# The last two node chunks of a graph layer, as four halves with a PSUM bank for each step

## The diff under test

The late chunks are cut into four halves of 256 columns. The first product of halves 0 to 3 goes to the banks `ps_h0`, `ps_h1`, `ps_a`, `ps_g`, the second to `ps_w0`, `ps_w1`, `ps_h0`, `ps_h1`, the projection to the two banks of `ps_pair`, `ps_a` and `ps_g`. The waits that guarded two alternating banks are gone. A chunk is stored once both of its halves are copied. The four filler products behind the last first product (`keep_turning(FILL_CHUNK)`) are gone; the 14 at a layer's start (`FILL_FIRST`) stay, and wait for the copies of the last projection. `late_halves` is common code; the branch for unsorted edges now holds chunks 0 to 2 alone. Counters of the steps count 7 a layer (`STEPS`) instead of 5 where they count products, clamps, exponentials and softplus. Not shown: the same renumbering in the early chunks and in the three last layers, and `chunks_behind_edges` on ScalarE and VectorE.

```diff
@@ -71,6 +71,9 @@
 
 EARLY_AT = [3, 5, 6]
 EARLY = len(EARLY_AT)
+HALF = CH // 2
+NLATE = 2 * (NCH - EARLY)
+STEPS = EARLY + NLATE
...
@@ -312,6 +315,7 @@
             ("n_prod1", "n_clamp", "n_exp", "n_act", "n_ssp", "n_prod2"))
         turned, staged, rest_done = sem("turned"), sem("staged"), sem("rest_done")
         out_prod, out_copied = sem("out_prod"), sem("out_copied")
+        half_h, half_proj, half_copied = sem("half_h"), sem("half_proj"), sem("half_copied")
         x_in, h_kept = sem("x_in"), sem("h_kept")
         h_done, agg_clear, z_done = sem("h_done"), sem("agg_clear"), sem("z_done")
         centring_set = sem("centring_set")
@@ -416,6 +420,15 @@
 
         def col(t, c):
             return t[:, c * CH:(c + 1) * CH]
+
+        def half_of(t, i):
+            return t[:, i % 2, i // 2 * HALF:(i // 2 + 1) * HALF]
+
+        half_first, half_second, half_rows = ([t[:, 0:HALF] for t in banks] for banks in
+                                              (ps_h + ps_turn, ps_w + ps_h, ps_t + ps_turn))
+
+        def late_col(t, i):
+            return t[:, EARLY * CH + i * HALF:EARLY * CH + (i + 1) * HALF]
...
-            def late_chunks(layer, first):
-
+            def edges_ended(layer):
+
+                pe.wait_ge(node_w_in, layer * 16 + 16)
                 pe.wait_ge(picked_done, (layer + 1) * (K * (NIT * J)) + PRIME)
-                pe.wait_ge(node_w_in, layer * 16 + 16)
                 pe.wait_ge(add_done[(U - 1) % M], (layer + 1) * (K * (NIT * J)) + PRIME)
-                for c in range(first, NCH + 2):
-                    if c < NCH:
-                        if c >= first + 2:
-                            pe.wait_ge(n_ssp, layer * NCH + c - 1)
+
+            def chunks_behind_edges(layer):
+
+                edges_ended(layer)
+                for c in range(EARLY + 2):
+                    if c < EARLY:
+                        if c >= 2:
+                            pe.wait_ge(n_ssp, layer * STEPS + c - 1)
                         pe.matmul(ps_h[c % 2][:, :], node_w[:, NW_CW2:NW_CW2 + F], col(aggT, c),
                                   start=True, stop=True).then_inc(n_prod1, 1)
-                        if c == NCH - 1:
-                            keep_turning(FILL_CHUNK)
                     d = c - 1
-                    if first <= d < NCH:
-                        pe.wait_ge(n_ssp, layer * NCH + d + 1)
-                        if d >= first + 2:
+                    if 0 <= d < EARLY:
+                        pe.wait_ge(n_ssp, layer * STEPS + d + 1)
+                        if d >= 2:
                             pe.wait_ge(h_done, layer * NCH + d - 1)
                         pe.matmul(ps_w[d % 2][:, :], node_w[:, NW_LIN:NW_LIN + F], hid[:, d % 2, :],
                                   start=True, stop=True).then_inc(n_prod2, 1)
                     d = c - 2
-                    if d >= first:
+                    if d >= 0:
                         pe.wait_ge(h_done, layer * NCH + d + 1)
                         project(d, d, node_w[:, NW_NEXT:NW_NEXT + F], layer * NCH + NCH + d + 1)
+
+            def project_half(layer, i):
+
+                c, half = EARLY + i // 2, i % 2
+                pe.wait_ge(half_h, layer * NLATE + i + 1)
+                if i < 2:
+                    pe.wait_ge(proj_copied, layer * NCH + NCH + EARLY + 2)
+                for j in range(HALF // P):
+                    first = c * CH + half * HALF + j * P
+                    mm = pe.matmul(half_rows[i][:, j * P:(j + 1) * P], hT[:, first:first + P],
+                                   node_w[:, NW_NEXT:NW_NEXT + F], start=True, stop=True)
+                mm.then_inc(proj_done if half else half_proj, 1)
+
+            def late_halves(layer):
+
+                edges_ended(layer)
+                pe.wait_ge(n_ssp, layer * STEPS + EARLY)
+                pe.wait_ge(h_done, layer * NCH + EARLY)
+                for i in range(NLATE + 2):
+                    if i < NLATE:
+                        pe.matmul(half_first[i], node_w[:, NW_CW2:NW_CW2 + F], late_col(aggT, i),
+                                  start=True, stop=True).then_inc(n_prod1, 1)
+                    d = i - 1
+                    if 0 <= d < NLATE:
+                        pe.wait_ge(n_ssp, layer * STEPS + EARLY + d + 1)
+                        pe.matmul(half_second[d], node_w[:, NW_LIN:NW_LIN + F], half_of(hid, d),
+                                  start=True, stop=True).then_inc(n_prod2, 1)
+                    if i >= 2:
+                        project_half(layer, i - 2)
...
@@ -764,6 +808,7 @@
                                     second_product(uses, it, i - 2, layer)
                                 if i == 1:
                                     with pe.If(k * NIT + it < 1):
+                                        pe.wait_ge(proj_copied, layer * NCH + NCH + 2)
                                         keep_turning(FILL_FIRST)
...
+            def keep_half(layer, i, next_half):
+
+                c = EARLY + i // 2
+                if i % 2 == 0:
+                    act.wait_ge(half_proj, layer * (NLATE // 2) + i // 2 + 1)
+                    act.copy(stage[:, c, 0:HALF], half_rows[i]).then_inc(half_copied, 1)
+                else:
+                    act.wait_ge(half_copied, layer * (NLATE // 2) + i // 2 + 1)
+                    act.wait_ge(proj_done, layer * NCH + NCH + c + 1)
+                    act.copy(stage[:, c, HALF:CH], half_rows[i]).then_inc(proj_copied, 1)
+                    store(stage[:, c, :], c, layer * NCH + NCH + c + 1, next_half)
+
+            def late_halves(layer, next_half):
+
+                for i in range(NLATE + 2):
+                    if i < NLATE:
+                        act.wait_ge(n_clamp, layer * STEPS + EARLY + i + 1)
+                        act.activation(half_of(xc, i), half_of(xc, i), ACT.Exp).then_inc(n_exp, 1)
+                        act.wait_ge(n_exp, layer * STEPS + EARLY + i + 1)
+                        act.activation(half_of(lg, i), half_of(xc, i), ACT.Ln, bias=half_col[:, :], scale=0.5
+                                       ).then_inc(n_act, 1)
+                    if i >= 2:
+                        keep_half(layer, i - 2, next_half)
...
                                     seed(uses, u - 1)
                     uses = Uses(act, layer * (K * NIT) + k * NIT + (NIT - 1))
                     seed(uses, U - 1)
-                with act.If(load_early(act, NIT - 1) > 0):
-                    late_chunks(layer, EARLY, next_half)
-                with act.Else():
-                    late_chunks(layer, 0, next_half)
+                with act.If(load_early(act, NIT - 1) < 1):
+                    chunks_behind_edges(layer, next_half)
+                late_halves(layer, next_half)
...
+
+            def late_halves(layer):
+
+                for i in range(NLATE + 2):
+                    if i < NLATE:
+                        dve.wait_ge(n_prod1, layer * STEPS + EARLY + i + 1)
+                        dve.tensor_scalar(half_of(xc, i), half_first[i], node_w[:, NW_CB2:NW_CB2 + 1],
+                                          XCLAMP, ALU.add, ALU.min).then_inc(n_clamp, 1)
+                    if 1 <= i <= NLATE:
+                        d = i - 1
+                        dve.wait_ge(n_act, layer * STEPS + EARLY + d + 1)
+                        dve.scalar_tensor_tensor(out=half_of(hid, d), in0=half_first[d], scalar=cb2_ln2[:, :],
+                                                 in1=half_of(lg, d), op0=ALU.add, op1=ALU.max).then_inc(n_ssp, 1)
+                    if i >= 2:
+                        d = i - 2
+                        h = late_col(hT, d)
+                        dve.wait_ge(n_prod2, layer * STEPS + EARLY + d + 1)
+                        dve.scalar_tensor_tensor(out=h, in0=half_second[d], scalar=node_w[:, NW_LB:NW_LB + 1], in1=h,
+                                                 op0=ALU.add, op1=ALU.add).then_inc(half_h, 1)
+                dve.wait_ge(half_h, layer * NLATE + NLATE)
+                dve.sem_inc(h_done, NCH - EARLY)
+                dve.sem_inc(h_kept, NCH - EARLY)
```

More of the change, by code:

```diff
@@ L786, in _ @@
                                 with pe.If(early_step > 0):
-                                    chunk_prod2(layer * NCH + load_early(pe, it, 1))
+                                    chunk_prod2(layer * STEPS + load_early(pe, it, 1))
                     uses = Uses(pe, layer * (K * NIT) + k * NIT + (NIT - 1))
@@ L792, in _ @@
                         aggregate(uses, i - 4)
[L793 to L796, removed]
+                with pe.If(load_early(pe, NIT - 1) < 1):
+                    chunks_behind_edges(layer)
+                late_halves(layer)
             def centre(r, c):
@@ L842, in gin_prod1 @@
                 if c >= 2:
-                    pe.wait_ge(n_act, (g + L0) * NCH + c - 1)
+                    pe.wait_ge(n_act, g * NCH + L0 * STEPS + c - 1)
                 pe.matmul(ps_h[c % 2][:, :], gin_w[:, GW_W1:GW_W1 + F], xc[:, c % 2, :],
@@ L847, in gin_prod2 @@
```

(49 more changed lines are left out.)

## What the kernel has to compute

```python
def ssp(x):
    return jax.nn.softplus(x) - LOG2
...
for l in range(L):                       # L = 6, N = 2500 nodes, H = F = 128, 82500 edges
    W = ssp(edge_attr @ mlp_w1[l] + mlp_b1[l]) @ mlp_w2[l] + mlp_b2[l]
    W = W * C[:, None]
    xf = h @ conv_w1[l]
    msg = xf[src] * W
    agg = jax.ops.segment_sum(msg, dst, num_segments=N)
    x2 = agg @ conv_w2[l] + conv_b2[l]
    h = h + (ssp(x2) @ lin_w[l] + lin_b[l])
...
for l in range(W1.shape[0]):             # 3 layers, on x after a layer norm
    agg = jax.ops.segment_sum(h[src], dst, num_segments=n)
    z = (1.0 + eps[l]) * h + agg
    hid = jnp.maximum(z @ W1[l] + b1[l], 0.0)
    h = hid @ W2[l] + b2[l]
```

## Where the time went without the edit

| | |
|---|---|
| time, median of 3 runs | 4609.14 us (4601.07 to 4612.91) |
| the profiled execution | 4614.31 us, span 4612.0 us, mean granted clock 0.934 |
| TensorE, products | 4009.8 us busy, 87% of the span |
| TensorE, weight loads | 3026.0 us, 66% |
| GpSimd | 3037.9 us, 66% |
| VectorE | 3019.5 us, 65% |
| ScalarE | 2157.0 us, 47% |
| longest lines of the chain that ended last | gathers L567 34%, first product L758 7%, second product L657 7%, window product L672 7% |

### Profiler output for the unedited kernel

The page is one execution under the profiler, slowest core; times in us unless marked ns, Lnnn a source line. Parts: engine busy times, 40 slices in busy tenths (PEclk is TensorE's granted clock), DMA queues, the critical chain, the costliest instruction groups (busy, mean ns, idle before and its releaser), DMA issues.

```text
span 4612.0 us, 88769 instructions
## 1 busy us (share of the span) xinstructions
PE 4009.8 (87%) x24401; PEld 3026.0 (66%) x24684; DVE 3019.5 (65%) x8088; ACT 2157.0 (47%) x3585; POOL 3037.9 (66%) x3160
## 2 busy tenths in 40 slices
PE   1068999998999999999999999999999999999898
PEld 0056777766777767777767677667777677777544
DVE  5035777777777767777777777767777677777412
ACT  0024555545555545555545555455555455555312
POOL 4735777757777757777757777677777577777100
PEclk6589999999999999999999999999999999999999
DMA  5166444434444444444444444444444444444100
GB/s 204 41 196 179 133 132 130 134 112 144 131 129 131 130 124 132 134 133 129 130 129 133 130 132 133 116 143 130 134 131 131 122 133 132 130 131 131 43 1 12
DMA packets 341103, 574.94 MB, mean 125 GB/s; under 512 B 95082, under 2 KB 133428, under 8 KB 339124
## 3 DMA queue, kind: packets, MB, share of 16 engines
q1 hardware_dynamic: 218700, 357.07, 25.0%
q0 software_dynamic: 100160, 203.51, 16.7%
q10 hardware_dynamic: 21928, 11.64, 0.9%
HBM read 524.00 MB, written 47.93 MB: 124 GB/s over the span
## 4 chain that ended last, share of the span: by engine, by line
POOL 37%; PE 35%; issue 15%; DVE 5%; DMA 3%; DVEq 2%; ACT 1%; SPq 0%; POOLq 0%; ACTq 0%
POOL rows L567 34%; PE ps_h L758 7%; PE ps_w L657 7%; PE ps_a L672 7%; PE ps_pair L871 4%; POOL permuted L542 3%; PE ps_a L669 2%; PE ps_a L646 2%; PE ps_pair L684 2%; DMA hid<-permuted 1%; DVE aggT L1365 1%; DMA counts<-in_rec 1%; DVEq L334 1%; PE ps_pair L686 1%; PE ps_w L632 1%
## 5 line engine op out<-in xcount | busy, mean ns | idle before, releaser
L567 POOL DMA_INDIRECT rows<-node_table,src_all x2982 | 2863.8, 960 | 1050.6 <-issue 1042.4
L657 PEld LDWEIGHTS ps_w<-edge_w,hid 128*128 128x128 f32 x8064 | 1082.7, 199 | 442.5 <-issue 442.3
L1036 ACT ACTIVATE xc<-ps_h 128x512 f32<-128x512 f32 x1008 | 602.5, 598 | 1272.1 <-PE ps_h L758 1256.5
L657 PE MATMUL ps_w<-edge_w,hid 128*128 128x128 f32 x8064 | 1115.6, 283 | 42.5 <-ACT ps_w L1001 42.1
L758 PE MATMUL ps_h<-buffers,edge_w 112*128 112x512 f32 x2016 | 1136.0, 647 | 10.6 <-issue 5.9
L1527 DVE SCALAR_TENSOR_TENSOR hid<-xc,ps_h 128x512 f32<-128x512 f32 x1008 | 689.7, 684 | 456.3 <-PE ps_w L657 286.1
L672 PE MATMUL ps_a<-hot,ex_msg 128*128 128x32 f32 x6048 | 802.2, 277 | 122.5 <-DVE aggT L1372 61.5
L672 PEld LDWEIGHTS ps_a<-hot,ex_msg 128*128 128x128 f32 x6048 | 739.5, 193 | 161.6 <-issue 150.2
L1001 ACT COPY ps_w<-seed_rows 128x512 f32<-128x512 f32 x1008 | 589.7, 585 | 367.3 <-DVE ex_msg L1384 359.4
L1038 ACT ACTIVATE xc<-xc,half_col 128x512 f32<-128x512 f32 x1008 | 727.5, 722 | 33.0
L1384 DVE TENSOR_TENSOR ex_msg<-ps_w,rows 128x512 f32<-128x512 f32 x756 | 517.2, 684 | 119.4 <-DMA rows<-node_table,src_all 110.9
(11 more groups left out here) (229 smaller groups left out, 2891.9 us busy)
## 6 DMA issues: line engine op xcount, KB each, us to landing
buffers<-in_attr SPq DMA_DIRECT2D x756, 224.0 KB
buffers<-src_select SPq DMA_DIRECT2D x252, 256.0 KB
buffers<-attr_permuted SPq DMA_DIRECT2D x252, 224.0 KB
rows<-node_table,src_all POOLq DMA_INDIRECT x2982
src_select<-ex_msg SPq DMA_DIRECT2D x42, 256.0 KB, 3.1
attr_permuted<-ex_msg SPq DMA_DIRECT2D x42, 224.0 KB, 2.6
permuted<-aggT SPq DMA_DIRECT2D x7, 1248.0 KB, 17.8
hid<-permuted SPq DMA_DIRECT2D x42, 208.0 KB, 3.6
```

The source lines that it names most:

```text
L567: pool.indirect_dma_start(out=rows[:, use % RS, t * F:(t + 1) * F], out_offset=None, in_=table_d[half][:, :], in_offset=bass.IndirectOffse ...
L657: mm = pe.matmul(ps_w[u % 2][:, t * F:(t + 1) * F], hid[:, u % 2, t * P:(t + 1) * P], edge_w[:, EW_W2:EW_W2 + F], start=False, stop=(t == ...
L1036: act.activation(xc[:, u % 2, :], ps_h[u % 2][:, :], ACT.Exp).then_inc(exp_done, 1)
```

## On the chip

Slower: a run takes 0.51% more time than it did.

The changed kernel takes 4628.7 us (median of 9 runs, 4622.19 to 4637.97) against 4608.31 us (10 runs of the kernel before, 4600.72 to 4614.49). The ratio is 1.0051, 95% interval 1.0040 to 1.0062: slower by half a per cent. The ratio stands for the means, which differ by 23.4 us; the two medians differ by 20.4 us. The profiled execution has a span of 4626.6 us at a mean granted clock of 0.929 (0.934 before).

A forecast was written before the change was run, and what follows sets the result against it. The prediction took the serial stretch at each layer's end as the bound: 1.6 us later at full clock, 4 us at 0.50, 2.2 us likeliest, 13 us over six layers, giving 4622 us, range 4608 to 4637.

The forecast's parts named there:

- Where the time is set: Layer's end, first late product to last copy: nothing overlaps, 10.54 us before; any lengthening delays the kernel six times over.
- Program order: Late stretch: TensorE issues in order, first products of halves 2 and 3 wait behind second products; a round takes 2.7 us.
- The price of a half: Late steps: a half costs about 0.64 of a whole; VectorE 0.48 us instead of 0.76, logarithm 0.46, copy 0.38.
- the round at full clock: Late stretch: clamp, softplus, second product, projection, first product: 0.48 + 0.48 + 0.6 + 0.5 + 0.6 us and gaps, 2.7 us.
- the first case: Late stretch with rounds at full clock: last copy ends near 12.1 us, 1.6 us later than before.
- the second case: Late stretch with the clock staying at 0.50: last copy ends near 14.5 us, 4 us later than before.
- The 1.6 us: Late stretch: the delay of the last copy per layer, summed from the rounds at full clock.
- What only shifts: Layer's end: the last store and what follows it only shift, with no change in length.
- The way to the other side: Layer's end: clock rises after three microseconds, smaller final steps and lone last transfer save 1 us, 4603 us; no separate chance.

## Afterwards

### Why the prediction was right, and which step missed

**Where the time is set.** The prediction placed the whole effect between a layer's first late product and the last copy of the node table, passed on six times. That held: this stretch grew from 10.55 to 14.56 us on average, 24.1 us over six layers, and the kernel became slower by 20.4 us in the medians (4628.7 against 4608.31 us) and 23.4 us in the means (ratio 1.0051, 1.0040 to 1.0062).

**The main cause.** TensorE's program in the changed kernel issues the first products of halves 2 and 3 behind the second products of halves 0 and 1. That makes the halves run one after another with gaps in TensorE's work, and with these gaps its clock stays at the lower level. With the four first products issued ahead and nothing else changed, the kernel took 4607.34 us, against 4607.94 us for the kernel before measured beside it (ratio 0.9994, 0.9984 to 1.0004), and the stretch 10.34 us instead of 14.56: all of the loss is gone.

How much of it is order alone shows at equal clock. Eight filler products (bf16 products whose result nobody reads) behind the layer's last window products kept the clock at 1.00 up to the stretch. Then the changed kernel took 10.97 us in the three layers whose clock held, the kernel before 9.29 us, and the changed kernel with the first products ahead 9.07 us. So order costs 1.90 us, the smaller pieces give back 0.22 us, and the change as a whole costs 1.68 of its 4.01 us at full clock. The low clock adds 14.56 - 10.97 = 3.59 us after and 10.55 - 9.29 = 1.26 us before: the other 2.33 us are clock.

The four fillers that the change dropped act inside that part. Put back into the gap behind the first two products they brought the changed kernel's stretch from 14.56 to 12.19 us, and the clock rose after about 3 us in two layers and 6 us in four; taken out of the kernel before, they raised its stretch from 10.55 to 11.92 us. The order is the root, since with the first products ahead the clock rose after 3 to 6 us without any filler.

**Program order.** The prediction read from the code that separate banks do not help while TensorE, and VectorE behind it, take their steps in order, and it summed rounds of clamp, softplus, second product and first product. The chain shows just these rounds: in the third layer the first product of half 2 starts at 2346.28 us, where the second product of half 0 ends, and that of half 3 at 2350.18 us, where the first projection ends. The Trainium skill, "PSUM — Partial Sum Buffer", section "Engine vs sequencer instructions", says that matmuls start and complete in program order; the trace agrees, as these two starts show.

**The price of a half.** About 0.64 of a whole was taken. Measured: VectorE 0.48 us against 0.75 us, logarithm 0.51 against 0.72 (0.46 expected), copy 0.37 against 0.59, second product 0.70 against 1.12 at full clock. Right for VectorE and the copy, low for the logarithm. A product of a half was put at 0.6 us at full clock and 1.0 us at 0.50. One that TensorE had to wait for took 0.70 and 1.22 us, one right behind another 0.45 and 0.87 us. So the round at full clock came out a little smaller than forecast: 2.58 us instead of 2.7 with a projection in it, 2.10 instead of 2.2 (the same sum without the 0.5 of the projection) without one.

**The step that missed: the clock.** The prediction gave two cases. Either the rounds run at full clock and the last copy ends 1.6 us later than before, or the clock stays low and it ends near 14.5 us, 4 us later. It took 2.2 us as likeliest, near the first case, thus 13 us in the kernel, little more than half of what came. What came is the second case: the granted clock was 0.50 for 9.7 to 10.0 us in layers 2 to 4, where the stretch took 13.75 us, and to the end of the stretch in layers 1, 5 and 6, where it took 15.4 us. The term of the sum that was mis-sized is the clock's: 0.6 us were taken on top of 1.6 us, and with 4.0 us in all it was 1.8 us a layer too small. The 1.6 us were near: where the clock rose after 3 and after 6 us, as it does with the four fillers put back, the changed kernel took 11.49 and 12.55 us, 0.9 and 2.0 us more than the kernel before. That 14.5 us meets the mean of 14.56 us is partly luck. With the clock low to the end the stretch took 15.4 us, 0.9 us more than the price of that case, and late rises in the other three layers brought the mean down. The Trainium skill, "TensorE: Matmul & The Clock Gate", section "What's actually happening", says that the throttled state is the default and that activity releases it. The trace agrees: in the kernel before the clock rose after 3.3 us of products without a gap in the third layer (in layers 2, 5 and 6 it took 5.6 to 5.8 us), and in the fifth layer of the changed kernel, where TensorE was busy for 2.77 of the first 4 us, it stayed at 0.50.

**What only shifts.** The prediction let the end of the chain merely shift. From the last copy to the next gather it took 4.09 us instead of 4.60, which gave back 2.6 us, and the first product began 0.37 instead of 0.14 us behind the last addition, which cost 1.4 us. The second comes with a branch and two waits more at the head of the stretch; no run took these apart, so that cause is open. The first is the layer's last store: from its issue to its landing it took 2.31 to 2.78 us (mean 2.42) instead of 2.69 to 3.40 us (mean 2.94), which is the whole 0.5 us. Before, the store of chunk 3 was still in flight for 1.1 to 2.2 us when that of chunk 4 was issued; now for 0.4 us in three layers and not at all in two. That less overlap made the store shorter fits these times, but no run tested it.

**The way to the other side** was a clock that rises after three microseconds as before, and a last transfer that runs alone, for 4603 us. The transfer did become shorter, by 0.5 us a layer, but the clock did not rise in time.

### What to carry to other kernels

Finer pieces in buffers of their own overlap only if each engine's program issues the independent pieces ahead of the dependent ones: look at the order in the instruction stream before counting banks. In a short serial stretch add up TensorE's work at the lower clock, unless a row shows the higher one, and ask what a longer gap or a dropped filler does to it. Filling idle gaps ahead of such a stretch can be worth more than cutting it: with eight fillers behind a layer's last window products the kernel before took 4596.06 us (ratio 0.9981, 0.9971 to 0.9990). The halves in their best order, with the same fillers, took 4600.68 us (ratio 0.9988, with an interval that holds 1).

### What the runs showed of the hardware

- The same program can enter a stretch at one clock and keep another: in the changed kernel with eight fillers behind the layer's last window products, three layers held 1.00 and took 10.97 us, three fell to 0.50 inside it and took 13.2 to 14.3 us.
- A product of 256 float32 columns that TensorE had to wait for stands in the chain, weight load included, with 0.70 us at full clock and 1.22 us at 0.50; 512 columns took 1.12 and 2.08 us. The half is more than half at either clock.
- Four bf16 filler products change the time of work that does not depend on them: with them taken out of the kernel before each stretch took 1.4 us more, with them put into the changed kernel 2.4 us less.
